# Pass 0 of a graph network: the last dense run summed from blocks instead of gathered rows

### What does this kernel compute?

```python
# pass 0
agg = segment_sum(x[src], dst, num_segments=6250)
h1 = (agg + x) @ W1 + b1                     # 6250 x 1024
h1 = relu(batchnorm(h1) * gamma + beta)
x1 = layernorm(x + relu(h1 @ W2 + b2))
# passes 1 to 3, with self loops added and degrees counted
deg = segment_sum(1, dst);  norm = rsqrt(deg)[src] * rsqrt(deg)[dst]
for W, b in three layers:
    h = relu(segment_sum((h @ W.T)[src] * norm, dst) + b)
out = layernorm(x1 + h)
```

### What does the change do?

The seven groups of the last dense run (groups 84 to 90, four blocks) are not gathered in pass 0 any more; only their edges are still counted. Their blocks are built first. `x` is split on the way into two float32r parts (`split_x` on VectorE, 49 row blocks loaded and stored to `xparts`), and for each of the four blocks of destinations TensorE does 49 steps of 128x128 by 128x512 (`quick_step`, 196 in all), which are spread over 16 gathered groups for each block. ScalarE issues the loads of blocks and rows and widens the counts (`quick_rows`, `quick_widen`). The sums take one bank of the accumulator memory, so the two banks of a built tile now overlap in one: tiles alternate between banks 5, 6 and 6, 7, where each had two of its own. The counts of degrees are kept as 16-bit integers. Column numbers are loaded into VectorE's registers by `columns` (without the bounds check at run time) instead of `value_load`.

```diff
+    QD = ND - 1
+    QN = NSG[QD]
+    QGROUPS = list(range(*DENSE[QD]))
+    GATH0 = [k for k in range(NG) if k not in QGROUPS]
+    QSTART, QLEN = 14, 16
+    QFIRST = [QSTART + r * (QLEN + 1) for r in range(QN)]
+    for q in range(QN * NB):
+        QSTEPS_AT[UNIT[QFIRST[q // NB] + q % NB * QLEN // NB]].append(q)
...
-            gather(0, x, EVERY)
+            gather(0, x, GATH0)
...
+            def quick_rows(q):
+                b = q % NB
+                wait(act, s_qstep, q - 2)
+                act.wait_ge(s_xst[b % 2], (b // 2 + 1) * 16)
+                act.dma_start(hq[:, q % 3, :].bitcast(F32), xparts[b * P:(b + 1) * P, :]).then_inc(s_qr[q % 3], 16)
+
+            def quick_widen(q):
+                n, bl = q // BLOCKS, q % BLOCKS
+                if bl == 0:
+                    act.wait_ge(s_ql[n % 2], (n // 2 + 1) * 16)
+                wait(act, s_qstep, q - 1)
+                act.copy(wideq[:, q % 2, :], abq[:, n % 2, bl * P:(bl + 1) * P]).then_inc(s_qw, 1)
...
             def build(t):
                 pe.wait_ge(s_oh, t + 1)
-                wait(pe, s_ba, t - 1)
-                for e in range(2):
-                    ins = pe.matmul(ps[:, BUILDBANK[t % 2] + e, 0:JW // 2], lohot[:, t % TB, :], jhot[:, t % TB, e * JW // 2:(e + 1) * JW // 2],
+                n = JW // PARTS
+                for e in (FREE[t % 2], 1 - FREE[t % 2]):
+                    wait(pe, s_ba, t - 1 if e == FREE[t % 2] else t)
+                    ins = pe.matmul(built(t)[:, e, :], lohot[:, t % TB, :], jhot[:, t % TB, e * n:(e + 1) * n],
                                     start=True, stop=True)
                 ins.then_inc(s_bm, 1)
+
+            def quick_step(q):
+
+                r, b = q // NB, q % NB
+                pe.wait_ge(s_qr[q % 3], (q // 3 + 1) * 16)
+                pe.wait_ge(s_qw, q + 1)
+                if b == 0 and r > 0:
+                    pe.wait_ge(aggs[0]["kept"], QSUMS[r - 1] + 1)
+                pe.matmul(ps[:, QBANK, :], wideq[:, q % 2, :], hq[:, q % 3, :],
+                          start=(b == 0), stop=(b == NB - 1)).then_inc(s_qstep, 1)
...
+            def columns(row, at, n, most):
+
+                _, starts = nc.values_load_multi_w_load_instructions(
+                    row[0:1, at:at + n], [mybir.EngineType.DVE], min_val=0, max_val=most,
+                    skip_runtime_bounds_check_because="the row is cut to these bounds where it is made")
+                return starts
...
+            def split_x(b):
+                dve.wait_ge(s_xq[b % 2], (b // 2 + 1) * 16)
+                t = xsplit(b)[0:xrows(b), :]
+                dve.tensor_scalar(t[:, 0:D].bitcast(I32), t[:, D:HALVED * D].bitcast(I32), UPPER, None,
+                                  ALU.bitwise_and).then_inc(s_xd, 1)
+                dve.wait_ge(s_xd, 2 * b + 1)
+                dve.tensor_tensor(t[:, D:HALVED * D], t[:, D:HALVED * D], t[:, 0:D], ALU.subtract).then_inc(s_xd, 1)
...
             def add_tile(t):
                 if t in FIRST:
                     clear_block(FIRST.index(t))
-                off = dve.value_load(offs[0:1, t:t + 1], min_val=0, max_val=P - SPAN)
+                off, = columns(offs, SEQ[t], 1, P - SPAN)
```

More of the change, by code:

```diff
@@ L12 @@
 U8 = mybir.dt.uint8
+U16 = mybir.dt.uint16
 U32 = mybir.dt.uint32
@@ L38 @@
 FRONT = 4
+PARTS = 2
+FAR = 1000
 def gnn_kernel(nc, x, src, dst, w1, b1, gamma, beta, w2, b2, wl, bl, out):
@@ L75, in gnn_kernel @@
     DLOADS = NB // BLOCKS
+    QD = ND - 1
[4 more added lines that the diff above has]
+    QFIRST = [QSTART + r * (QLEN + 1) for r in range(QN)]
+    counted = [q0 + QLEN // 2 for q0 in QFIRST][:len(QGROUPS) - QN]
+    ORD, UNIT, QSUMS = [], [], []
+    for n, k in enumerate(GATH0):
+        UNIT.append(len(ORD))
+        ORD.append(k)
+        if n - QLEN + 1 in QFIRST:
+            QSUMS.append(len(ORD))
+        if n - QLEN + 1 in QFIRST or n in counted:
+            ORD.append(QGROUPS[len(ORD) - len(UNIT)])
+    assert sorted(ORD) == list(range(NG)) and len(QSUMS) == QN
+    QSTEPS_AT = [[] for _ in range(NG)]
+    for q in range(QN * NB):
+        QSTEPS_AT[UNIT[QFIRST[q // NB] + q % NB * QLEN // NB]].append(q)
+    XSPLIT_AT = {UNIT[3 + b // 2]: list(range(b, min(b + 2, NB))) for b in range(0, NB, 2)}
     ENDS = [9, 23, 37, NSP - 8]
@@ L123, in bounds @@
         return least, most
-    added0 = EVERY
+    added0 = [ORD.index(k if k not in QGROUPS else QGROUPS[0] - 1) for k in range(NG)]
+    assert QSUMS[-1] <= added0[QGROUPS[0]]
     added1 = [SPARSE.index(k) if k in SPARSE else 1 + ENDS[[g0 <= k < g1 for g0, g1 in DENSE].index(True)]
@@ L130, in gnn_kernel @@
     bound0, bound1 = bounds(added0, AT0), bounds(added1, AT1)
-    LEAST = [max(a, b) for a, b in zip(bound0[0], bound1[0])]
-    MOST = [min(a, b) for a, b in zip(bound0[1], bound1[1])]
+    MID = [(k + 0.5) * GE * N / E for k in range(NG)]
+    LEAST = [max(a, b, int(m) - FAR) for a, b, m in zip(bound0[0], bound1[0], MID)]
+    MOST = [min(a, b, int(m) + FAR) for a, b, m in zip(bound0[1], bound1[1], MID)]
+    assert (2 * FAR * E / N / GE + 3) * GE < 65536
     ORDER0 = [c for cs in AT0 for c in cs]
@@ L140, in gnn_kernel @@
     EARLY_AT, LATE_AT = [[] for _ in range(NG)], [[] for _ in range(NG)]
[L141 to L153, removed]
+    BORD = [*range(S0[QD], S0[QD + 1]), *range(S0[QD])]
+    FIRST, LAST, SEQ = [], [], []
+    for n, sg in enumerate(BORD):
+        d = max(d for d in range(ND) if S0[d] <= sg)
+        t0 = T0[d] + (sg - S0[d]) * SUPER
+        tiles = min(DT[d] - (sg - S0[d]) * SUPER, SUPER)
+        k, e = (2 + m * (len(GATH0) - 3) // NS for m in (n, n + 1))
+        at, end = len(SEQ), len(SEQ) + tiles
+        SEQ += range(t0, t0 + tiles)
+        FIRST.append(at)
+        LAST.append(end - 1)
+        for here, m in (((LATE_AT[UNIT[k]], 5), (EARLY_AT[UNIT[k + 1]], 3), (LATE_AT[UNIT[k + 1]], 3)) if e - k == 3 else
+                ((LATE_AT[UNIT[k]], 4), (EARLY_AT[UNIT[k + 1]], 2), (LATE_AT[UNIT[k + 1]], 2),
+                 (EARLY_AT[UNIT[k + 2]], 2), (LATE_AT[UNIT[k + 2]], 2))):
+            here += range(at, min(at + m, end - 1))
+            at = min(at + m, end - 1)
+        EARLY_AT[UNIT[e - 1]] += range(at, end)
     BUILD_AT = [a + b for a, b in zip(EARLY_AT, LATE_AT)]
-    assert sum(BUILD_AT, []) == list(range(NT))
+    assert sum(BUILD_AT, []) == list(range(NT)) == sorted(SEQ)
     x1_d = nc.dram_tensor("x1_d", (N, D), F32).ap()
@@ L268, in gnn_kernel @@
         KCOLS = DEGC + DH * HID + HT * (NCH + 1) * 6
-        UCOLS = max(KCOLS + 2 * HT * CHUNK, 2 * ACOLS + BCOLS + 2 * MSG * P)
+        UCOLS = max(KCOLS + 2 * HT * CHUNK, 2 * ACOLS + BCOLS)
+        wide = sb("wide", [P, 2, MSG, P], F32R)
+        wflat = wide[:, :, :, :].rearrange("p u s n -> p (u s n)")
+        QROWS = HALVED * D
+        hq = wflat[:, 0:3 * QROWS].rearrange("p (s n) -> p s n", s=3)
+        wideq = wflat[:, 3 * QROWS:3 * QROWS + 2 * P].rearrange("p (u n) -> p u n", u=2)
+        abq = sb("abq", [P, 2, BLOCKS * P], U8)
         u_at[0] = 0
         with nc.sbuf_tensor("ureg", [P, UCOLS], F32) as ureg:
-            degrow = part(ureg, DEGC)
+            degrow = part(ureg, DEGC).bitcast(U16)
             w1_s = part(ureg, DH * HID).rearrange("p (h n) -> p h n", h=DH)
@@ L334, in gnn_kernel @@
         s_bst = sem("s_bst")
+        s_xq = [sem(f"s_xq{i}") for i in range(2)]
+        s_xd = sem("s_xd")
+        s_xst = [sem(f"s_xst{i}") for i in range(2)]
+        s_ql = [sem(f"s_ql{i}") for i in range(2)]
+        s_qr = [sem(f"s_qr{i}") for i in range(3)]
+        s_qw = sem("s_qw")
+        s_qstep = sem("s_qstep")
+        s_dega = sem("s_dega")
+        s_degx = sem("s_degx")
         s_ld = [sem(f"s_ld{i}") for i in range(2)]
@@ L474, in gnn_kernel, with built, xrows, xsplit @@
         OWNBANK = (1, 0, 0, 0)
-        BUILDBANK = (2, 6)
+        STRIPBANK, SUMBANK, QBANK = (2, 4, 4, 4), (3, 5, 5, 5), 4
+        KEYBANK = (0, 4)
+        FREE = (0, 1)
+        def built(t):
+            return ps[:, 5 + t % 2:7 + t % 2, 0:JW // PARTS]
+        def xrows(b):
+            return REMB if b == NB - 1 else P
+        def xsplit(b):
+            at = b % 2 * HALVED * D
+            return us[:, :, :, :].rearrange("p u h n -> p (u h n)")[:, at:at + HALVED * D]
         def load_edges(eng, t, e, landed):
@@ L539, in store_block @@
                 sp.wait_ge(s_ba, LAST[g] + 1)
-                d = max(d for d in range(ND) if S0[d] <= g)
-                sp.dma_start(ad_d[d, :, g - S0[d], :],
+                d = max(d for d in range(ND) if S0[d] <= BORD[g])
+                sp.dma_start(ad_d[d, :, BORD[g] - S0[d], :],
                              ablk[:, 0:NB, :].rearrange("p b n -> p (b n)")).then_inc(s_bst, 16)
@@ L546, in _ @@
             sp.wait_ge(s_bz, 1)
-            for t in parts:
+            for t in (*parts, xparts):
                 sp.dma_start(t[N:NB * P, :], vreg[0:P - REMB, 0:HALVED * D]).then_inc(s_pad, 16)
-            for k in EVERY:
+            for k in range(NG):
```

(117 more changed lines are left out.)

37 lines of the change are left out of this document (20 added, 17 removed).

### What did one profiled run look like?

How to read it: one execution, slowest core, us unless ns; L and a number is a source line. 1 busy time by engine, 2 the same in 40 slices (tenths; PEclk the granted TensorE clock), 3 DMA queues, 4 the chain that set the end, 5 groups by cost and what they waited for, 6 DMA issues and landing times.

```text
span 2962.9 us, 45867 instructions
## 1 busy us (share of the span) xinstructions
PE 2407.1 (81%) x15812; PEld 1784.5 (60%) x15812; DVE 1428.4 (48%) x3544; ACT 956.4 (32%) x1512; POOL 2032.5 (69%) x2155
## 2 busy tenths in 40 slices
PE   3676667666666669989999987999999788999986
PEld 2444444444444457867777765777776566777764
DVE  7777778678677756741313133122323322324234
ACT  0111111111111115545444443444444343343431
POOL 6777777777777750027777775777777757777773
PEclk7788888888788879999999999999999999999997
DMA  4454544554454448978989898788889978888893
GB/s 135 140 162 144 160 161 142 162 160 159 141 162 159 144 131 292 341 266 274 310 274 299 276 333 268 252 282 293 278 290 305 312 232 267 266 271 273 258 330 104
DMA packets 361539, 681.85 MB, mean 230 GB/s; under 512 B 44243, under 2 KB 190633, under 8 KB 355403
## 3 DMA queue, kind: packets, MB, share of 16 engines
q0 software_dynamic: 103152, 296.88, 32.2%
q10 hardware_dynamic: 154688, 222.02, 22.5%
q1 hardware_dynamic: 103451, 159.81, 15.2%
HBM read 560.99 MB, written 117.51 MB: 229 GB/s over the span
## 4 chain that ended last, share of the span: by engine, by line
PE 56%; DVE 18%; DMA 10%; issue 8%; DVEq 5%; ACT 2%; POOL 0%; SPq 0%; ACTq 0%
PE ps L1058 29%; PE ps L922 8%; PE ps L904 6%; PE ps L960 6%; DVE vreg L1239 5%; DMA hbuf<-parts_d 4%; PE ps L970 4%; DMA xs<-in_x_dram 3%; DVEq L1232 3%; PE ps L934 2%; DMA xs<-x_d 1%; DVE vreg L1226 1%; DVE vreg L1219 1%; DVE acc L1199 1%; PE ps L947 1%
## 5 line engine op out<-in xcount | busy, mean ns | idle before, releaser
L619 POOL DMA_INDIRECT ring<-table_d,idx x1248 | 1198.4, 960 | 449.9 <-issue 377.5
L1058 PE MATMUL ps<-wide,hbuf 128*128 128x512 f32 x4116 | 1047.8, 407 | 49.7 <-DMA hbuf<-parts_d 34.4
L619 POOL DMA_INDIRECT ring<-in_x_dram,idx x832 | 818.4, 984 | 264.1 <-issue 251.8
L1058 PEld LDWEIGHTS ps<-wide,hbuf 128*128 128x128 f32 x4116 | 767.6, 193 | 277.9 <-issue 68.1
L779 ACT CAST wide<-abuf 128x1024 fp32r<-128x1024 uint8 (+1 forms) x588 | 552.3, 940 | 648.2 <-PE ps L1058 645.9
L1199 DVE TENSOR_TENSOR acc<-acc,ps 128x256 f32 x260 | 107.8, 415 | 672.8 <-PE ps L922 668.2
L934 PE MATMUL ps<-vreg 128*128 128x300 bf16 x832 | 196.2, 344 | 251.6 <-DVE vreg L1239 220.7
L904 PE MATMUL ps<-ring,hot 128*32 128x256 f32 x4160 | 318.7, 428 | 78.5 <-issue 52.0
L922 PE MATMUL ps<-place,strips 128*128 128x128 f32 x2080 | 322.9, 305 | 66.4 <-ACT strips L666 34.6
L922 PEld LDWEIGHTS ps<-place,strips 128*128 128x128 f32 x2080 | 300.9, 216 | 106.7 <-ACT strips L666 53.4
L1239 DVE TENSOR_TENSOR vreg<-vreg,ps 128x600 f32 x416 | 326.6, 785 | 77.5 <-DVE vreg L1239 23.9
(11 more groups left out here) (131 smaller groups left out, 1535.9 us busy)
## 6 DMA issues: line engine op xcount, KB each, us to landing
hbuf<-parts_d ACTq DMA_DIRECT2D x84, 1024.0 KB
hbuf<-parts_d ACTq DMA_DIRECT2D x84, 768.0 KB, 8.3
abuf<-ad_d ACTq DMA_DIRECT2D x63, 896.0 KB
parts_d<-vreg SPq DMA_DIRECT2D x72, 512.0 KB, 5.3
h_d<-ureg SPq DMA_DIRECT2D x23, 1024.0 KB, 7.8
ureg<-h_d POOLq DMA_DIRECT2D x23, 1024.0 KB, 8.2
ad_d<-vreg SPq DMA_DIRECT2D x28, 784.0 KB, 4.3
ring<-table_d,idx POOLq DMA_INDIRECT x1248, 5.3
```

The source lines that it names most:

```text
L619: pool.indirect_dma_start(out=ring[:, i % SLOTS, j, :], out_offset=None, in_=table[0:N, :], in_offset=at).then_inc(g["rows"][i % SLOTS], 16)
L1058: ins = pe.matmul(ps[:, 2 + 4 * q + h, 0:(n1 - 4 * q) * P].rearrange("p (s n) -> p s n", n=P), hbuf[:, bl, e * D + h * P:e * D + (h + 1) * P],
```

### How long did it take before?

| what | value |
|---|---|
| median of 3 runs | 2960.75 us (2957.37 to 2966.05) |
| profiled execution | 2964.67 us, its span 2962.9 us |
| mean granted TensorE clock | 0.906 |
| busy share of the span | PE 81%, PEld 60%, DVE 48%, ACT 32%, POOL 69% |
| 600 to 800 us (pass 0): busy | PE 135.83, PEld 92.02, DVE 144.59, ACT 28.59, POOL 153.06 us; granted clock 0.80; DMA share 0.50, 159 GB/s |
| 1350 to 2960 us (mostly passes 1 to 3): busy | PE 1462.45, DVE 466.15, POOL 1166.99 us; granted clock 0.96; DMA share 0.83, 275 GB/s |

### What was predicted before the run?

Pass 0 was bound by the gather, then, once 72 us shorter, by VectorE and TensorE: 58 - 45 - 58, 45 us earlier, plus a few us from lighter loads later, about 50 us gained: 2908 us, between 2882 and 2952.

### What happened to the run time?

The edit cost 6.9% of the run time.

The changed kernel took 3163.62 us (median of 9 runs, 3153.54 to 3170.99), the kernel before 2959.88 us beside it (10 runs): a ratio of 1.0692, 95% interval 1.0672 to 1.0712. It is slower by 204 us, far outside the predicted range.

The account below looks back on a forecast made before the run.

Parts of the forecast that it names:

- the shared bank's term: Pass 0, TensorE: half of each product waits for the addition before, 0.2 us over 416 tiles, 80 us, half of it hidden.
- The gather sets the pace: Pass 0, GpSimd: 379 indirect DMAs hardly wait for ring slots (3.5 us); seven groups fewer shorten it by at most 72 us.
- 58 us of slack: Pass 0, TensorE: its 57.7 us of unreleased waits ahead of the strips, read as waiting for rows, are the consumers' slack.
- The steps cost 80 us of TensorE: Pass 0, TensorE: 196 steps at 0.41 us, 80 us, part inside its 209.5 us of waiting for additions; 40 us counted.
- Splitting x takes VectorE 35 us: Pass 0, VectorE: splitting x in 49 blocks at an estimated 0.7 us each adds about 35 us.
- The lighter register load saves 45 us: Register loads ahead of VectorE's additions hold 3% of the chain, 89 us; the lighter load should save about half, 45 us.
- Half of the 115 us of additions falls into waits: Pass 0: VectorE and TensorE wait for each other in turn, so half of the 115 us of added load is hidden.
- a gain of about 45 us: Pass 0: the consumers end 58 - 45 - 58 = 45 us earlier, with half of the added load hidden in waits.
- a loss of 12 us: Pass 0: consumers need 70 us more less 58 us of slack, so 12 us lost if all were in series.
- The strongest way to the other side: TensorE, in order, stalls 0.5 us at each of 196 steps, on top of 12 us: about 3070 us; chance of slower 0.10.

### Why was the prediction wrong?

**The main cause of the 204 us is the bank that neighbouring tiles of products share.** Taken out of the full change (each tile in one bank of its own, its two halves overlapping, so that the work is the same and the numbers are meaningless), it gave back 157 us (3163.62 to 3006.46 us); put alone into the kernel before, it cost 119 us (2959.96 to 3079.19 us). Leaving out the steps from blocks gave back 64 us (3163.62 to 3099.64 us). With neither steps nor sharing the kernel took 2939.40 us, so everything else of the change together gains 21 us. These three, -21 + 160 + 64, make up the 204 us by the way they are measured, each kernel against the next; what the runs show is that the order hardly matters: sharing cost 160 us without the steps and 157 us with them.

The step that failed is the size of the shared bank's term. The prediction knew the wait, put it at 0.2 us for each of 416 tiles, hid half of that, and then half of what was left, so that 20 us of it entered the forecast, where 157 to 160 us were measured. The spacing of additions grew by 0.41 us with nothing between them (0.97 to 1.38) and by 0.25 us with one pair of one-hot tiles between (1.15 to 1.40). An estimate from these medians, 139 x 0.41 + 145 x 0.25, gives 93 us in those pairs alone. The rest of the 157 us has no line of its own; what fits, beside a lower clock (last section), is TensorE's order: while half a product waits for an addition, everything behind it in TensorE's queue waits too, the strips among it, and the gather waits for the strips (280.7 us in all, 3.5 us before). How the rest divides was argued, not isolated.

Two buffers that overlap in one bank are no two whole buffers. Before, TensorE could make tile t+1 while VectorE added tile t; with the shared bank a turn lies in series: add, signal, half a product, signal. The half has to wait because neighbouring tiles use the same 300 columns of bank 6: without the wait it would overwrite products that VectorE has not added yet. The Trainium skill, page "Perfetto Trace Analysis", section "Matmuls", says that independent groups of matmuls should rotate through different banks so that reading one overlaps the making of the next; the trace agrees, with 0.97 us against 1.38 us from addition to addition.

Point by point:

- *The gather sets the pace, and seven groups fewer give up to 72 us.* The gather did set it before (3.5 us of waiting for slots). But with neither steps nor sharing the kernel took 2939.40 us, 21 us less, and pass 0 only 8 us less (1052 to 1044 us), with the gather waiting 46.7 us for slots.
- *The consumers have 58 us of slack, TensorE's waits for rows.* Over-read. The 57.7 us are the idle time of the weight loads ahead of the strips, in 135 waits. The multiplications themselves waited 18.6 us (first line, kernel before, 100 to 1150 us). In the changed kernel, where GpSimd stood 280.7 us for slots and no strips began less than 3 us after their last gather had left GpSimd, that row is gone, and the weight loads are idle for nearly as long as before (second line, 100 to 1300 us; total, times, longest). So most of the 58 us was no wait for rows, and about 19 us were there to give back.

```profile
PE ps L904 <- issue: 18.6, 10, 4.3
```

```profile
PEld ps L1033 <- issue: 52.5, 154, 0.7
```

- *The steps cost 80 us of TensorE at 0.41 us, half of it inside its waits.* Too low: 0.57 us each with banks of their own, 0.61 us in the change, 100 to 107 us in all, and 21 us of waiting for rows. Of that 64 to 67 us reach the time, about half.
- *Splitting x takes VectorE 35 us.* As sized: 20.4 + 0.4 us for the subtractions and 13.7 + 0.3 us for the masks. How much of it reaches the time wasn't run alone.
- *The lighter register load saves 45 us.* Not seen where it was expected: with banks of their own, additions follow each other in 0.97 us with the old load and with the new. On the chain of pass 0 the loads ahead of the additions held 7.9% before; with neither steps nor sharing all loads of the new kind held 5.4%, some 25 us less by an estimate from these shares; what of it reaches the time wasn't run alone.
- *Half of the 115 us of additions falls into waits.* This halving made a gain of about 45 us out of a loss of 12 us; without it the prediction would have had the right side, though not the size. The two largest terms did not hide behind each other: the steps cost 64 us beside the shared bank and 67 us without it, sharing 160 us without the steps and 157 us with them.
- *The strongest way to the other side: TensorE stalls 0.5 us at each of 196 steps for rows or widened counts, 3070 us.* The loss came, but by another way: TensorE's wait for the steps' rows was 21.8 us in all.

What stays open: what each of the other parts costs or gives with neither steps nor sharing. By the waits for rows the shorter gather could give some 19 us there; the lighter loads, the split, the same 416 tiles spread over fewer groups and the later retiring of the columns that wait for the last block come on top; none was run alone. Nor was it separated why sharing costs 157 to 160 us with 97 groups and 119 us with 104; that the longer gather left slack for it, and the lower clock below, both fit.

### What carries over to other kernels?

When a change needs one more bank, price what the bank did before. Here two buffers that touched in one bank lost most of what double buffering gave, and the price was not the wait of one tile but the turn around two engines, times the number of tiles, and what stood behind it in TensorE's order besides. Before idle time is counted as slack, check what it waits for: of 58 us read as waits for rows about 19 were. Once the followers have less slack than the cut is worth, terms on them add up; don't discount them because an engine shows idle time.

### What did the runs show of the hardware that was not expected?

TensorE's granted clock was lower in the kernels where TensorE was held up by the shared bank, not in those where it had more to do. Busy time by engine from 200 to 1000 us, then the granted clock, the DMA share and GB/s, of the change:

```profile
200.00:1000.00 800.00, 538.23 (x3845) 336.49 (x3845) 509.11 (x1262) 145.55 (x420) 473.67 (x480) 0.74 0.60 195
```

and of the change with each tile in a bank of its own:

```profile
200.00:1000.00 800.00, 554.91 (x4535) 359.29 (x4534) 585.30 (x1475) 169.78 (x490) 555.06 (x563) 0.84 0.70 226
```

The granted clock is the mean of two levels, 1.2 and 2.4 GHz, as a share of the higher. In the same stretch it was 0.83 before, 0.78 with sharing alone, 0.72 with sharing and without the steps, 0.81 with neither. The halves of `build` with 300 columns each took a mean of 344 ns before, 369 ns with sharing alone and 375 ns after; the share of them that took more than 400 ns rose from 34% before to 53% after. So TensorE's waits for the shared bank come back a second time as slower work in the turn that causes them; how much of the 157 us that is was not isolated.
